# A graph attention layer on one core: the last pass of the layer norm goes from GpSimd to DVE, and one bias is computed earlier

## The chip, the cores and the metric

The kernel runs on one core of a Trainium2 chip. The metric is the device time of one execution in microseconds. A core has five instruction queues that run beside each other, each strictly in its own order: PE (TensorE, matmuls and transposes), DVE (VectorE), ACT (ScalarE), POOL (GpSimd) and SP (SyncE, which here issues nearly all DMAs). An engine waits at a semaphore when its next instruction says so, and everything behind that instruction on the same engine waits too.

## The reference

For 4096 nodes with 256 features, `h = x @ W.T`, `src = h @ a1`, `dst = h @ a2`. The scores are `e[i, j] = leaky_relu(src[i] + dst[j], 0.2)`, set to -9e15 where `adj[i, j] == 0`. Then `attention = softmax(e, axis=1)`, `y = x + attention @ h`, and the result is `(y - mean(y)) / sqrt(var(y) + 1e-5)` over the 256 features of each row. All in float32; `adj` is 4096 x 4096 int32, 64 MB.

## The kernel before, in words

**Tiles.** The 4096 rows are 32 tiles (NT) of 128 rows. For each tile the kernel holds a row block `e32` of 128 x 4096 scores (4 buffers, NS), makes it into attention weights, transposes those, and multiplies them with `h`. To keep float32 accuracy with fp16 matmuls, both the weights and `h` are split in a high and a low fp16 part; a tile's product is high x high, high x low and low x high.

**Prologue.** x is transposed on PE; `h` is computed in 16 pairs of tiles (`h_pair(g)`) in three PSUM buffers; ACT writes the high part of each pair (L441), DVE the low part (L585) and the column `src` of the pair (`s_columns`, L557). In between, ACT and DVE fit in the first steps of tiles 0 and 1 at fixed groups g: on DVE the masked maxima in four pieces (L515, L521) and the first low part of tile 0, `low(0, 0)` at g = 13; on ACT the leaky relu and exponential of tile 0 and its two high parts, `high(0, 0)` at g = 10 and `high(0, 1)` at g = 12.

**One tile in the main loop,** by engine:
- DVE: `penalty(t)` (L501) makes a mask from the adjacency. `masked_d(t)` (L508) adds it to `dst` into `e32`, with the row's maximum into `wmax`; it signals `v_done`.
- POOL: `exp_bias(t)` (L295, L297, L301) makes the exponential's bias of tile t from that maximum and from `s_shift`, which `shift` (L332, L334) has made of the column `src`.
- ACT: `prelu(t)` (L396), then `expo(t)` (L404) with the bias, the row sum into `den`. Then the high fp16 part: for half of the columns from PSUM after a PE transpose (`high_flipped`, L427), for the other half in the row layout (`high`, L417).
- DVE: the low parts, in the same two forms, `low_flipped` (L540) and `low` (L531).
- SP: transposing DMAs of the row-layout parts (`turn_hi`, L239; `turn_lo`, L247), the load of a later tile's adjacency, the store of a finished tile and the load of x for the addition.
- PE: `product(t)`: the high part against both parts of h (L722, L723), the low part (L728), the transposes of the next tile (`flip(t + 1)`, L707), and the flipped half (L734, L735, L736). Tile 0 and the last two tiles are turned by DMA alone, with no flipped half.
- POOL: `inv_sum(t)` (L308, L311) makes the inverse row sum; ACT's `scaled(t)` (L434) applies it to the product, giving `y`; POOL's `add_x(t)` (L318) adds x.
- DVE: `moments(t)` (L545, L549, L551) makes mean and variance and signals `veps_done`. POOL's `normalise(t)` computes the inverse root (L323) and then the whole pass over 128 x 256 (L328) into one of two output buffers, which SP stores.

**The order of each queue is written out by hand.** POOL's iteration t:
```
exp_bias(t + 1); inv_sum(t - 1); normalise(t - 5); add_x(t - 3)
```
DVE's iteration t (from 3 to 32):
```
low(t - 1); penalty(t + 1); masked_d(t + 1); low_flipped(t - 1); moments(t - 4)
```
The waits around the change: `exp_bias(t + 1)` waits for `masked_d(t + 1)`; `inv_sum(t - 1)` for the exponential of t - 1; `normalise` for `veps_done` of its tile and for the store of the tile two before it; `add_x` for `scaled` of its tile. `high(1, 0)` writes over the low rows of tile 0 and waits until those have been transposed. The shifts come in two steps: columns 0 and 1 after the first pair of h, and the other 30 after the last; `exp_bias(1)` came behind the second step, as the first thing in the loop.

Of the kernel before, what the change touches and what calls it, by code (L numbers as in the profile page):

```python
# [8 lines left out]
ALU = mybir.AluOpType  # L9
# [12 lines left out]
def gat_layer(nc, x, adj, W, a1, a2, identity, out):  # L22
    N, F = x.shape
    NT = N // P
# [10 lines left out]
    NY = 4  # L35
# [25 lines left out]
    with ctx:  # L61
# [216 lines left out]
        @block.gpsimd  # L278
        def _(pool):
            nc.gpsimd.memset(ones[:], 1.0).then_inc(consts, 1)  # L280
            nc.gpsimd.memset(powers[:, 0:1], -1.0).then_inc(consts, 1)
            nc.gpsimd.memset(powers[:, 1:2], -0.5).then_inc(consts, 1)
            nc.gpsimd.memset(powers[:, 2:3], 0.5).then_inc(consts, 1)
            pool.wait_ge(consts, 4)

            pool.wait_ge(xsq_read, 1)
            nc.gpsimd.tensor_tensor(mag2[:, 0:1], xsq_max[:], powers[:, 2:3], ALU.pow).then_inc(xroot_ready, 1)  # L287

            def exp_bias(t):
                r = t % 2  # L290
                pool.wait_ge(v_done, t + 1)
                pool.wait_ge(s_shifted, 2 if t < TP else 4)
                if t >= 2:
                    pool.wait_ge(exp_done, t - 1)
                nc.gpsimd.tensor_scalar(eb_pos[:, r:r + 1], wmax[:, t % NS:t % NS + 1], -1.0, s_shift[:, t:t + 1],  # L295
                                        ALU.mult, ALU.add).then_inc(pos_done, 1)
                nc.gpsimd.tensor_scalar(eb_neg[:, r:r + 1], wmax[:, t % NS:t % NS + 1], -ALPHA, as_shift[:, t:t + 1],  # L297
                                        ALU.mult, ALU.add).then_inc(neg_done, 1)
                pool.wait_ge(pos_done, t + 1)
                pool.wait_ge(neg_done, t + 1)  # L300
                nc.gpsimd.tensor_scalar(ebias[:, r:r + 1], eb_pos[:, r:r + 1], eb_neg[:, r:r + 1], None,  # L301
                                        ALU.min).then_inc(ebias_done, 1)

            def inv_sum(t):
                pool.wait_ge(exp_done, t + 1)
                if t >= 4:
                    pool.wait_ge(scaled_done, t - 3)
                nc.gpsimd.tensor_scalar(dsum[:, t % 2:t % 2 + 1], den[:, t % 4:t % 4 + 1], sigma[:, 0:1], None,  # L308
                                        ALU.mult).then_inc(dsum_done, 1)
                pool.wait_ge(dsum_done, t + 1)  # L310
                nc.gpsimd.tensor_tensor(rden[:, t % 4:t % 4 + 1], dsum[:, t % 2:t % 2 + 1], powers[:, 0:1],  # L311
                                        ALU.pow).then_inc(rden_done, 1)

            def add_x(t):
                r = t % NY
                pool.wait_ge(scaled_done, t + 1)
                pool.wait_ge(xr_in[t % 2], 16 * (t // 2 + 1))
                nc.gpsimd.tensor_tensor(y[:, r, :], y[:, r, :], xr[:, t % 2, :], ALU.add).then_inc(y_done, 1)  # L318

            def normalise(t):  # L320
                r = t % NY
                pool.wait_ge(veps_done, t + 1)
                nc.gpsimd.tensor_tensor(rstd[:, r:r + 1], veps[:, r:r + 1], powers[:, 1:2], ALU.pow  # L323
                                        ).then_inc(rstd_done, 1)
                pool.wait_ge(rstd_done, t + 1)
                if t >= 2:
                    pool.wait_ge(stored[t % 2], 16 * (t // 2))
                nc.gpsimd.tensor_scalar(o_sb[:, t % 2, :], y[:, r, :], mv[:, r, 0:1], rstd[:, r:r + 1],  # L328
                                        ALU.subtract, ALU.mult).then_inc(norm_done, 1)

            def shift(cols):
                nc.gpsimd.tensor_scalar(s_shift[:, cols], s_col[:, cols], -1.0, SHIFT, ALU.mult, ALU.add  # L332
                                        ).then_inc(s_shifted, 1)
                nc.gpsimd.tensor_scalar(as_shift[:, cols], s_col[:, cols], -ALPHA, SHIFT, ALU.mult, ALU.add  # L334
                                        ).then_inc(s_shifted, 1)

            pool.wait_ge(s_copied, 1)
            shift(slice(0, TP))
            exp_bias(0)
            pool.wait_ge(s_copied, NP)  # L340
            shift(slice(TP, NT))
            pool.wait_ge(sigma_ready, 1)
            for t in range(NT):
                if t + 1 < NT:
                    exp_bias(t + 1)
                if t >= 1:
                    inv_sum(t - 1)
                if t >= 5:
                    normalise(t - 5)
                if t >= 3:  # L350
                    add_x(t - 3)
            inv_sum(NT - 1)
            normalise(NT - 5)
            for t in range(NT - 3, NT):
                normalise(t - 1)
                add_x(t)
            normalise(NT - 1)

        @block.scalar
        def _(act):  # L360
# [77 lines left out]
            for g in range(NP):  # L438
                act.wait_ge(h_ready, g + 1)
                hp = tp[g % RC].rearrange("p (t f) -> p t f", t=TP)[:, :, 0:F]  # L440
                nc.scalar.activation(h_hi[:, g * TP:(g + 1) * TP, :], hp, ACT.Copy, scale=sigma[:, 0:1]  # L441
                                     ).then_inc(hhi_done, 1)
                if g == 4:
                    prelu(0)
                elif g == 7:
                    expo(0)
                elif g == 10:
                    high(0, 0)
                elif g == 12:
                    high(0, 1)  # L450
            prelu(1)
            expo(1)
# [15 lines left out]
        def _(dve):  # L468
# [35 lines left out]
            def masked_d(t):  # L504
                dve.wait_ge(mask_done, t + 1)
                if t >= NS:
                    dve.wait_ge(ebias_done, t - NS + 1)
                nc.vector.tensor_tensor_reduce(  # L508
                    out=e32[:, t % NS, :], in0=mask[:], in1=d_row[:], scale=1.0, scalar=-3e38, op0=ALU.add,
                    op1=ALU.max, accum_out=wmax[:, t % NS:t % NS + 1]).then_inc(v_done, 1)  # L510
# [23 lines left out]
            def low_flipped(t):  # L534
                r = t % NE
                for u in range(FLIPS[t]):
                    k = flips_to(t - 1) + u
                    at = DC + u * FC
                    dve.wait_ge(phi_done, k + 1)
                    nc.vector.tensor_tensor(eT[:, 2 * r + 1, at:at + FC], tp[k % RC], eT[:, 2 * r, at:at + FC],  # L540
                                            ALU.subtract).then_inc(plo_done, 1)

            def moments(t):
# [3 lines left out]
                if t >= NY:  # L547
# [3 lines left out]
                nc.vector.tensor_scalar(veps[:, t % NY:t % NY + 1], mv[:, t % NY, 1:2], EPS, None, ALU.add  # L551
                                        ).then_inc(veps_done, 1)

            def s_columns(g):
                dve.wait_ge(h_ready, g + 1)
                hs = tp[g % RC].rearrange("p (t f) -> p t f", t=TP)[:, :, F]
                nc.vector.tensor_copy(s_col[:, g * TP:(g + 1) * TP], hs).then_inc(s_copied, 1)  # L557
# [23 lines left out]
            for g in range(NP):  # L581
                dve.wait_ge(hhi_done, g + 1)
                if g:
                    s_columns(g)
                nc.vector.scalar_tensor_tensor(  # L585
                    out=h_lo[:, g * TP:(g + 1) * TP, :],
                    in0=tp[g % RC].rearrange("p (t f) -> p t f", t=TP)[:, :, 0:F], scalar=sigma[:, 0:1],
                    in1=h_hi[:, g * TP:(g + 1) * TP, :], op0=ALU.mult, op1=ALU.subtract).then_inc(hlo_done, 1)
                if g == 0:
                    dve.wait_ge(drow_copied, NG)  # L590
                if g < 4:
                    masked_d_piece(0, g)
                elif g == 4:
                    masked_d_max(0)
                elif g == 5:
                    penalty(1)
                elif 7 <= g < 11:
                    masked_d_piece(1, g - 7)
                elif g == 11:
                    masked_d_max(1)  # L600
                elif g == 13:
                    low(0, 0)
            low(0, 1)
            penalty(2)
# [5 lines left out]
            for t in range(3, NT + 1):  # L610
                for k in range(TURNS[t - 1]):
                    low(t - 1, k)
                if t + 1 < NT:
                    penalty(t + 1)
                    masked_d(t + 1)
                low_flipped(t - 1)
                if t >= 4:
                    moments(t - 4)
            for t in range(NT - 3, NT):
                moments(t)  # L620

        @block.tensor
        def _(pe):
# [143 lines left out]
```

## Time and profile before

| | |
|---|---|
| time, median of 3 runs | 472.14 us (470.93 to 474.74) |
| the profiled execution | 474.07 us, its span 472.2 us |
| busy, of the span | PE 443.0 us (94%), DVE 415.7 (88%), ACT 391.5 (83%), POOL 347.3 (74%) |
| the chain that ended last, by engine | DVE 52%, issue 23%, PE 11%, DMA 5%, POOL 4%, ACT 3% |
| costliest POOL groups | L328 145.7 us in 32, L318 110.5 us in 32 |
| longest waits on POOL's work | DVE L545 on L318 17.7 us, ACT L404 on L301 7.6 us |

The span is the time from the first to the last instruction on record; the execution's own time has a little more around it. Busy counts the time in which an engine has an instruction running, and for POOL that includes time in which the instruction stands still inside. PE's matmuls are pipelined, so a single one shows 0.27 us where the next follows after 0.11.

### The profile page before, as it was taken

How to read it: one execution, taken by the hardware profiler on the slowest of the kernel's cores; microseconds unless marked ns; L12 is line 12 of the kernel's file. 1: busy time of each engine (PE TensorE's matmuls, PEld its weight loads, DVE VectorE, ACT ScalarE, POOL GpSimd, SP SyncE). 2: the span in 40 equal slices, each digit the busy share in tenths (PEclk: the TensorE clock that was granted, in tenths of full speed). 3: DMA queues.
4: the chain of work that ended last, by engine and by line, in shares of the span. 5: the costliest groups of instructions: out<-in, count | busy, mean ns of one | idle time of the engine just before them, and what ended most of it. 6: DMA issues, size and time to landing. Idle time of an engine off the chain costs nothing.

```text
span 472.2 us, 9366 instructions
## 1 busy us (share of the span) xinstructions
PE 443.0 (94%) x3812; PEld 398.0 (84%) x3812; DVE 415.7 (88%) x416; ACT 391.5 (83%) x262; POOL 347.3 (74%) x269
## 2 busy tenths in 40 slices
PE   5988984999999999999999999999999999989993
PEld 4976773998999999998999988888999988879883
DVE  4966984999999999999999999999999999998401
ACT  2935755999999999999999999999999998998600
POOL 0000054281399999999999999999999999999725
PEclk9999897999999999999999999999999999999998
DMA  7991085999999999999999999999999999997971
GB/s 247 402 416 54 17 154 202 261 268 274 286 289 285 287 265 266 264 271 269 257 280 292 272 262 267 267 302 271 287 268 285 285 268 264 251 232 156 192 154 45
DMA packets 164650, 117.33 MB, mean 248 GB/s; under 512 B 147840, under 2 KB 160512, under 8 KB 160512
## 3 DMA queue, kind: packets, MB, share of 16 engines
q1 hardware_dynamic: 163920, 116.67, 95.8%
q8 instruction: 30, 0.49, 0.4%
q10 hardware_dynamic: 688, 0.07, 0.1%
q14 instruction: 12, 0.10, 0.1%
HBM read 75.83 MB, written 4.19 MB: 169 GB/s over the span
## 4 chain that ended last, share of the span: by engine, by line
DVE 52%; issue 23%; PE 11%; DMA 5%; POOL 4%; ACT 3%; SPq 2%; POOLq 0%; DVEq 0%; ACTq 0%
DVE e L508 24%; DVE mask L501 12%; DVE eT L540 10%; DMA eT<-rows 2%; PE ps L660 2%; DVE stats L545 2%; PE ps L647 2%; DMA a<-in_L_gnn_a_dram 1%; DMA out_dram<-o_sb 1%; PE ps L707 1%; PE ps L674 1%; SPq L247 1%; DVE mv L549 1%; POOL eb_neg L297 1%; POOL eb_pos L295 1%
## 5 line engine op out<-in xcount | busy, mean ns | idle before, releaser
L328 POOL TENSOR_SCALAR o_sb<-y,mv,rstd 128x256 f32<-128x256 f32 x32 | 145.7, 4552 | 13.9 <-DMA out_dram<-o_sb 10.7
L508 DVE CUSTOM_DVE_ANT_0 e<-mask,d_row 128x4096 f32<-128x4096 bf16 x30 | 136.6, 4553 | 1.0
L722 PE MATMUL ps<-h_hi,eT 128*128 128x256 f16 x560 | 124.0, 273 | 5.5 <-DMA eT<-rows 5.3
L396 ACT ACTIVATE e<-e,s_col 128x4096 f32<-128x4096 f32 x32 | 119.0, 3718 | 11.3 <-DVE wmax L508 9.8
L735 PE MATMUL ps<-h_lo,eT 128*128 128x256 f16 x464 | 126.5, 273 | 0.0
L736 PE MATMUL ps<-h_hi,eT 128*128 128x256 f16 x464 | 126.5, 273 | 0.0
L734 PE MATMUL ps<-h_hi,eT 128*128 128x256 f16 x464 | 126.5, 273 | 0.0
L404 ACT ACTIVATE e<-e,ebias 128x4096 f32<-128x4096 f32 x32 | 118.8, 3712 | 7.6 <-POOL ebias L301 7.6
L723 PE MATMUL ps<-h_lo,eT 128*128 128x256 f16 x560 | 124.0, 272 | 0.0
L318 POOL TENSOR_TENSOR y<-y,xr 128x256 f32<-128x256 f32 x32 | 110.5, 3455 | 0.0
L531 DVE TENSOR_TENSOR rows<-e,rows 128x2048 f16<-128x2048 f32 x33 | 76.5, 2319 | 12.9 <-ACT rows L417 12.8
L501 DVE TENSOR_SCALAR mask<-e 128x4096 bf16<-128x4096 int32 x32 | 73.4, 2293 | 0.8 <-POOL mag L287 0.8
L540 DVE TENSOR_TENSOR eT<-ps,eT 128x1024 f16<-128x1024 f32 x58 | 68.0, 1213 | 1.6 <-ACT eT L427 1.6
L722 PEld LDWEIGHTS ps<-h_hi,eT 128*128 128x128 f16 x560 | 54.7, 98 | 14.7 <-issue 6.3
L728 PE MATMUL ps<-h_hi,eT 128*128 128x256 f16 x560 | 66.4, 273 | 0.0
L427 ACT CAST eT<-ps 128x1024 f16<-128x1024 f32 x58 | 55.8, 1015 | 11.0 <-PE ps L707 10.7
L707 PE MATMUL ps<-ident,e 128*128 128x128 f32 x464 | 57.1, 278 | 6.9 <-ACT e L404 6.9
L417 ACT CAST rows<-e 128x2048 f16<-128x2048 f32 x33 | 63.2, 1914 | 0.1
L728 PEld LDWEIGHTS ps<-h_hi,eT 128*128 128x128 f16 x560 | 54.9, 98 | 6.3
L723 PEld LDWEIGHTS ps<-h_lo,eT 128*128 128x128 f16 x560 | 54.7, 98 | 6.2
L707 PEld LDWEIGHTS ps<-ident,e 128*128 128x128 f32 x464 | 53.0, 144 | 7.6 <-ACT e L404 7.2
L736 PEld LDWEIGHTS ps<-h_hi,eT 128*128 128x128 f16 x464 | 45.4, 98 | 5.2
(74 smaller groups left out, 422.8 us busy)
## 6 DMA issues: line engine op xcount, KB each, us to landing
e<-in_adj_dram SPq DMA_DIRECT2D x32, 2048.0 KB, 8.9
eT<-in_x_dram SPq DMA_DIRECT2D x8, 512.0 KB, 9.0
xr<-in_x_dram SPq DMA_DIRECT2D x32, 128.0 KB, 7.9
out_dram<-o_sb SPq DMA_DIRECT2D x32, 128.0 KB, 8.3
eT<-rows SPq DMA_TRANSPOSE x66, 5.2
w_sb<-in_L_gnn_W_dram SPq DMA_DIRECT2D x1, 256.0 KB, 3.5
ident<-in_identity_dram ACTq DMA_DIRECT2D x1, 64.0 KB, 6.6
eT<-d_row SPq DMA_TRANSPOSE x4, 4.9
```

What stands on the lines that cost most here:

```text
L328: nc.gpsimd.tensor_scalar(o_sb[:, t % 2, :], y[:, r, :], mv[:, r, 0:1], rstd[:, r:r + 1], ALU.subtract, ALU.mult).then_inc(norm_done, 1)
L396: nc.scalar.activation(w, w, ACT.Prelu, bias=s_col[:, t:t + 1], alpha=ALPHA).then_inc(prelu_done, 1)
L404: nc.scalar.activation(w, w, ACT.Exp, bias=ebias[:, t % 2:t % 2 + 1], accum_out=den[:, t % 4:t % 4 + 1]).then_inc(exp_done, 1)
L501: nc.vector.tensor_scalar(mask[:], e32[:, t % NS, :].bitcast(i32), 0.0, -BIG, ALU.is_equal, ALU.mult).then_inc(mask_done, 1)
L508: nc.vector.tensor_tensor_reduce(out=e32[:, t % NS, :], in0=mask[:], in1=d_row[:], scale=1.0, scalar=-3e38, op0=ALU.add, op1=ALU.max, accu ...
L540: nc.vector.tensor_tensor(eT[:, 2 * r + 1, at:at + FC], tp[k % RC], eT[:, 2 * r, at:at + FC], ALU.subtract).then_inc(plo_done, 1)
L722: nc.tensor.matmul(sums, hiT[:, j, :], h_hi[:, j, :], start=(j == 0), stop=False)
L723: nc.tensor.matmul(sums, hiT[:, j, :], h_lo[:, j, :], start=False, stop=False)
L728: last = nc.tensor.matmul(sums, loT[:, j, :], h_hi[:, j, :], start=False, stop=(j == NT - 1))
L734: nc.tensor.matmul(sums, hiT[:, j, :], h_hi[:, j, :], start=False, stop=False)
L735: nc.tensor.matmul(sums, hiT[:, j, :], h_lo[:, j, :], start=False, stop=False)
L736: last = nc.tensor.matmul(sums, loT[:, j, :], h_hi[:, j, :], start=False, stop=(j == NT - 1))
```

## The change

POOL's `normalise(t)` is cut in two. The inverse root stays on POOL as `root(t)`, in the same place of POOL's queue. The pass that subtracts the mean and multiplies by the inverse root is the same instruction on DVE, as DVE's own `normalise(t)`, with a wait for the root; in DVE's iteration t it stands for tile t - 5 between `masked_d(t + 1)` and `low_flipped(t - 1)`, and at the end one follows each of the last moments. Besides, `exp_bias(1)` goes ahead of the shifts of the other 30 columns, and in the prologue `high(0, 0)`, `high(0, 1)` and `low(0, 0)` go to g = 8, 9 and 12 (from 10, 12 and 13).

```diff
 # POOL
-            def normalise(t):
+            def root(t):
                 r = t % NY
                 pool.wait_ge(veps_done, t + 1)
                 nc.gpsimd.tensor_tensor(rstd[:, r:r + 1], veps[:, r:r + 1], powers[:, 1:2], ALU.pow
                                         ).then_inc(rstd_done, 1)
-                pool.wait_ge(rstd_done, t + 1)
-                if t >= 2:
-                    pool.wait_ge(stored[t % 2], 16 * (t // 2))
-                nc.gpsimd.tensor_scalar(o_sb[:, t % 2, :], y[:, r, :], mv[:, r, 0:1], rstd[:, r:r + 1],
-                                        ALU.subtract, ALU.mult).then_inc(norm_done, 1)
...
             shift(slice(0, TP))
             exp_bias(0)
+            exp_bias(1)
             pool.wait_ge(s_copied, NP)
             shift(slice(TP, NT))
             pool.wait_ge(sigma_ready, 1)
             for t in range(NT):
-                if t + 1 < NT:
+                if 1 <= t < NT - 1:
                     exp_bias(t + 1)
                 if t >= 1:
                     inv_sum(t - 1)
                 if t >= 5:
-                    normalise(t - 5)
+                    root(t - 5)
                 if t >= 3:
                     add_x(t - 3)
...
 # ACT, in the prologue
-                elif g == 10:
+                elif g == 8:
                     high(0, 0)
-                elif g == 12:
+                elif g == 9:
                     high(0, 1)
...
 # DVE
+            def normalise(t):
+                r = t % NY
+                dve.wait_ge(rstd_done, t + 1)
+                if t >= 2:
+                    dve.wait_ge(stored[t % 2], 16 * (t // 2))
+                nc.vector.tensor_scalar(o_sb[:, t % 2, :], y[:, r, :], mv[:, r, 0:1], rstd[:, r:r + 1],
+                                        ALU.subtract, ALU.mult).then_inc(norm_done, 1)
...
-                elif g == 13:
+                elif g == 12:
                     low(0, 0)
...
                 if t + 1 < NT:
                     penalty(t + 1)
                     masked_d(t + 1)
+                if t >= 5:
+                    normalise(t - 5)
                 low_flipped(t - 1)
                 if t >= 4:
                     moments(t - 4)
+            normalise(NT - 4)
             for t in range(NT - 3, NT):
                 moments(t)
+                normalise(t)
```

## Rows read from the trace of the kernel before

**Rows 1.** the windows view: busy us (instructions) of PE, PEld, DVE, ACT, POOL; then PEclk, DMA
```profile
200.00:300.00 100.00, 99.36 (x908) 89.89 (x907) 99.10 (x78) 94.56 (x59) 96.83 (x67) 1.00 1.08 274
```

**Rows 2.** timeline of DVE, one steady tile: start us, us, engine, line, operation, tile
```profile
261.01 2.29 DVE L531 TENSOR_TENSOR rows<-e,rows 128x2048 f16<-128x2048 f32 x1
...
270.05 2.35 DVE L540 TENSOR_TENSOR eT<-ps,eT 128x1024 f16<-128x1024 f32 x2
...
273.06 2.29 DVE L531 TENSOR_TENSOR rows<-e,rows 128x2048 f16<-128x2048 f32 x1
```

**Rows 3.** timeline of PE, the low-part matmuls of two tiles that follow each other
```profile
260.54 1.91 PE L728 MATMUL ps<-h_hi,eT 128*128 128x256 f16 x16
...
272.76 1.91 PE L728 MATMUL ps<-h_hi,eT 128*128 128x256 f16 x16
```

**Rows 4.** instructions by line: shapes, xcount | busy us, mean ns | idle before
```profile
L328 POOL TENSOR_SCALAR o_sb<-y,mv,rstd 128x256 f32<-128x256 f32 x32 | 145.7, 4552 | 13.9 <-DMA out_dram<-o_sb 10.7
...
L501 DVE TENSOR_SCALAR mask<-e 128x4096 bf16<-128x4096 int32 x32 | 73.4, 2293 | 0.8 <-POOL mag L287 0.8
...
L545 DVE BATCH_NORM_STATS2 stats<-y 128x6 f32<-128x256 f32 x32 | 13.2, 414 | 17.7 <-POOL y L318 17.7
...
L551 DVE TENSOR_SCALAR veps<-mv 128x1 f32<-128x1 f32 x32 | 4.9, 154 | 1.1
```

**Rows 5.** timeline of POOL at the start, tile 1's bias
```profile
65.37 4.38 POOL L295 TENSOR_SCALAR eb_pos<-wmax,s_shift 128x1 f32<-128x1 f32 x1
```

**Rows 6.** timelines of ACT and of PE at the start
```profile
63.53 3.70 ACT L396 ACTIVATE e<-e,s_col 128x4096 f32<-128x4096 f32 x1
74.79 3.71 ACT L404 ACTIVATE e<-e,ebias 128x4096 f32<-128x4096 f32 x1 [7.56 <-POOL ebias L301]
...
64.53 0.28 PE L722 MATMUL ps<-h_hi,eT 128*128 128x256 f16 x1 [1.63 <-DMA eT<-rows]
...
78.64 3.59 PE L707 MATMUL ps<-ident,e 128*128 128x128 f32 x16 [6.95 <-ACT e L404]
```

**Rows 7.** timeline of DVE at the start, low parts of tiles 0 and 1
```profile
65.22 2.28 DVE L531 TENSOR_TENSOR rows<-e,rows 128x2048 f16<-128x2048 f32 x1
...
80.55 2.29 DVE L531 TENSOR_TENSOR rows<-e,rows 128x2048 f16<-128x2048 f32 x1 [6.35 <-ACT rows L417]
```

**Rows 8.** DMAs that write eT, 40 to 120 us
```profile
DMA to landing us min/median/max: 4.3/4.6/6.1
```

**Rows 9.** timelines of DVE and of POOL over one early iteration
```profile
116.45 2.29 DVE L531 TENSOR_TENSOR rows<-e,rows 128x2048 f16<-128x2048 f32 x1
...
125.33 0.08 DVE L508 DVE_READ_ACCUMULATOR2_ANT wmax<- 128x1 f32 x1
...
128.35 2.29 DVE L531 TENSOR_TENSOR rows<-e,rows 128x2048 f16<-128x2048 f32 x1
...
125.53 0.27 POOL L295 TENSOR_SCALAR eb_pos<-wmax,s_shift 128x1 f32<-128x1 f32 x1 [9.29 <-DVE wmax L508]
...
126.67 0.29 POOL L308 TENSOR_SCALAR dsum<-den,sigma 128x1 f32<-128x1 f32 x1 [0.16 <-issue]
...
127.58 0.55 POOL L323 TENSOR_TENSOR rstd<-veps,powers 128x1 f32<-128x1 f32 x1
```

**Rows 10.** timelines of SP, PE and POOL at the end
```profile
442.71 2.17 SPq L239 DMA_TRANSPOSE eT<-rows  x1
444.93 3.45 SPq L239 DMA_TRANSPOSE eT<-d_row  x1
...
461.29 3.66 PE L728 MATMUL ps<-h_hi,eT 128*128 128x256 f16 x32
...
468.82 1.23 POOL L328 TENSOR_SCALAR o_sb<-y,mv,rstd 128x256 f32<-128x256 f32 x1
```

**Rows 11.** timelines of DVE and of POOL where an addition meets a low part
```profile
103.97 2.87 DVE L531 TENSOR_TENSOR rows<-e,rows 128x2048 f16<-128x2048 f32 x1
...
103.97 0.73 POOL L318 TENSOR_TENSOR y<-y,xr 128x256 f32<-128x256 f32 x1
```

More of the change, by code:

```diff
@@ L352, in _ @@
             inv_sum(NT - 1)
-            normalise(NT - 5)
+            root(NT - 5)
             for t in range(NT - 3, NT):
-                normalise(t - 1)
+                root(t - 1)
                 add_x(t)
-            normalise(NT - 1)
+            root(NT - 1)
         @block.scalar
```

## The prediction, made before the changed kernel ran

> **What bounds the kernel now.** I read by stage first. In the middle of the span DVE and PE are both busy 99% of the time [rows 1], so shares alone don't say which of them sets the pace, and a microsecond added to either may count. The timelines of one tile do. DVE starts its difference of the high parts (L531) every 12.05 us, and nothing between two of them is idle [rows 2]. PE starts the same group of a tile (L728) every 12.22 us [rows 3]. So PE is the slower by 0.2 us a tile and carries a small backlog to the end, and DVE has no room at all: whatever is added to its queue lengthens its period, and after 0.2 us of it DVE is the bound.
>
> GpSimd looks heavy (the pass that the change moves, L328, takes 4.55 us on average, [rows 4]), but the same pass takes 1.23 us at the end, where DVE is quiet [rows 10]. It is mostly locked out by DVE, not working. So the gain to be had from moving it is not 4.55 us a tile. What matters is who waits for GpSimd.
>
> **Part 1, tile 1's bias earlier: a gain of 6.7 us.** Before, GpSimd reaches tile 1's bias only after the shifts of all columns, at 65.37, just as DVE runs long instructions: its first step, on one column, takes 4.38 us [rows 5], and the next one as long. ScalarE has the leaky relu of tile 1 ready at 67.2 and starts its exponential at 74.79, after 7.56 us idle, and PE stands 6.95 us before the transposes of tile 1, which then take 3.59 us where later ones take about 1.9 [rows 6]. With the bias early it is done before the relu, since tile 1's maximum comes while PE still computes h. The exponential then runs from 67.2 to 71.0.
>
> The next thing that is late is the high part of tile 1: it overwrites the low rows of tile 0, so it waits for their transposes. The second low part of tile 0 starts at 65.22 now [rows 7]; with the first one a step earlier the queue ahead of it is 0.7 to 0.9 us shorter, and it ends at about 66.6. A transpose lands 4.6 us after its issue, at most 6.1 in this stretch [rows 8]: 71.2 to 72.7. The copy takes 1.9, so DVE's low part of tile 1 can start at 73.1 to 74.6 where it started at 80.55 [rows 7]: 6.0 to 7.4 us earlier, I take 6.7. The two high parts of tile 0, which ScalarE does two and three groups earlier, let PE start the first product up to 1.63 us sooner, which is its wait for their transposes now [rows 6]; PE then stands for the exponential of tile 1 instead, so I count nothing for it. If that cover were gone, 1.63 us would be the most it is worth.
>
> **Part 2, the subtraction and multiplication on DVE: 3.4 us more per tile.** Here the order of the two queues decides. In iteration t, DVE now does: low parts of t-1, penalty and masked maximum of t+1, then normalise(t-5), then the flipped low parts and the moments. It waits for the root of tile t-5. In iteration t GpSimd does: exp_bias(t+1), inv_sum(t-1), then root(t-5), then the addition of x. And exp_bias(t+1) waits for the masked maximum of t+1, which is the instruction just ahead of normalise on DVE. So the root can't be done early, although its input is a whole iteration old: GpSimd begins the chain when the maximum is written, and DVE stands still until the sixth instruction of that chain is through. Behind the waiting normalise stand on DVE the flipped low parts, the moments and the next low part, for which PE, GpSimd and the transposes wait.
>
> The length of that wait is in the trace of before. The maximum of one tile is written at 125.41 (125.33 and 0.08); the first bias step starts at 125.53 and the root ends at 127.58 + 0.55 = 128.13 [rows 9]. That is 2.72 us, of which 0.16 is an unexplained gap that a steady iteration does not have: 2.54 to 2.56 without it. I take 2.54, with 2.72 as the upper bound; below it nothing reduces it, because DVE, being idle, does not lock GpSimd out.
>
> The instruction itself has no row on DVE. Below: DVE's two-operation pass over 4096 columns takes 2.29 us and the same over one column 0.15, so 256 columns would take 0.15 + 256/4096 x 2.14 = 0.29 us. Above: the statistics over the same 256 columns take 0.41 [rows 4]. I take 0.29, as it is the same operation on data in the same memory.
>
> Then GpSimd's addition of x. It is next in GpSimd's queue, its inputs are old, and it starts as the root ends, just ahead of normalise. When the two met before, at 103.97, the addition took 0.73 and DVE's L531 took 2.87 instead of 2.29, so 0.58 was lost [rows 11]. I charge normalise the same 0.58. (The Trainium skill, SBUF: State Buffer, section "Who interferes with whom", says that the one of the two that issues second is blocked fully until the first ends; by that rule the loss would be about 0.70 and the total some 3 us more. The row shows less, so the sum keeps 0.58.) Bounds: nothing, if this operation doesn't meet the addition, and 0.73.
>
> Against this stands what DVE gets back. The iteration with no pass of GpSimd beside its masked maximum took 128.35 - 116.45 = 11.90 us [rows 9], against 12.05 [rows 2]. New period: 11.90 + 2.54 + 0.58 + 0.29 = 15.3 us. PE needs 12.2 of it, ScalarE 11.4 (94.56% of 12.05, [rows 1, 2]), so DVE is the bound alone and PE's backlog is gone.
>
> **The sum.** The first iteration with a normalise is the one whose maximum was written at 125.41; it now comes at 125.41 - 6.7 = 118.7. The last maximum, that of tile 31, is 25 iterations later: 118.7 + 25 x 15.3 = 501.2.
>
> From there to the end: wait, normalise, flipped low parts and moments 3.4 + 3.0 (270.05 to 273.06 in [rows 2]); the two low parts of tile 30, 2 x 2.2, to 10.8; their last transpose is issued by 13.3 (an issue takes 2.2 to 3.5, [rows 10]), and I allow 0.9 for SP's store and load of x behind it; the two transposes of tile 31's high part are issued one after the other, 2.2 us apart [rows 10], and the second lands 5.2 later (an estimate between 4.6 and 6.1, [rows 8]), at 21.6. PE, with nothing queued, then does tile 31's 96 matmuls in three thirds of 3.5 us (32 take 3.66 to the last one's end, [rows 10]): 32.1. PE ended at 461.29 + 3.66 = 464.95 before, and the span at 472.2: 7.3 us. In that tail the last pass of GpSimd takes 1.23 [rows 10], which becomes 0.29, and the last addition stood behind another such pass, of which I count 1.0 as saved; the new tail is 5.3. Span: 501.2 + 32.1 + 5.3 = 538.6 us.
>
> Against this execution's own 472.2 that is +66.4. The profiled execution took 474.07, 1.9 us above the median of the runs (472.14); the difference carried to the median gives **539 us**.
>
> **The rivals.**
> 1. *The addition does not delay normalise.* For: the pass of GpSimd beside the masked maximum costs DVE only 0.15 us a tile, though it runs about 1 us into it. Period 14.7, last maximum at 487.5, end near 525.
> 2. *No gain at the start,* because the transposes of tile 0's low rows are the bound there: 539 + 6.7 = 546. Against it: the second low part of tile 0 ended at 67.5 and the copy that waits for its transposes ran just ahead of 80.55 [rows 7], far more than a landing apart.
> 3. *The wait is hidden (faster).* If the root came before the masked maximum ended, DVE would pay 0.3 us a tile and get 0.15 back; PE at 12.22 would stay the bound, and the start's 6.7 and the tail's 2.0 would be kept: about 463.5. For it: the root's input is ready an iteration earlier. Against it: GpSimd's queue is in order and exp_bias(t+1) stands ahead. It decides by one number, the idle time in front of normalise: under 0.2 us this rival holds, at 2.5 the forecast does.
> 4. *PE's clock.* PE would now stand about 3 us in each tile (15.3 - 12.2). The trace shows a long stand followed by 16 transposes at 3.59 us instead of 1.9 [rows 6]. One such stretch a tile adds 1.7, less than the 3 spare; it costs at most twice that in the tail. Only if PE ran slow for most of every tile would it become the bound, above 550.
> 5. *Nothing moves,* if the bias gain and the added work cancel within 1%; that needs a wait of about 0.2 us a tile, which no row suggests.
>
> **How the numbers follow.** Chances: forecast (534 to 548) 0.55, rival 1 (521 to 531) 0.25, rival 2 0.07, rival 3 0.05, rival 4 0.05, rival 5 0.03. The gap of 0.16 in every iteration would add 4 us, the bounds of the landing time 0.7 either way; these are in the forecast's own range. The range of 8 in 10 takes rivals 1 and 2 in: 520 to 551. About 1% is what a measurement can tell from no change: faster 0.05, the same 0.03, slower 0.92.
>
> **What would show it.** In the timeline of DVE: an idle time of about 2.5 us ahead of each normalise, released by GpSimd's root, 26 times; normalise at about 0.9 us (0.3 if rival 1 holds); DVE's period at 15.3. GpSimd's busy time falls far below 347 us. PE waits at its flipped products for DVE. At the start, tile 1's bias before 62 us and its exponential at 67. Were the idle time ahead of normalise near zero, the reading of the two queues would be wrong, and with it the sign.

## The result, and the profile after

The changed kernel takes 546.46 us (median of 4 runs, 544.95 to 546.99) against 471.53 us for the kernel before, which has one run more here than in the table above: a ratio of 1.157, with a 95% interval of 1.152 to 1.162. The profiled execution has a span of 545.2 us, 73.0 more than before. The forecast was 539 us, with a range of 520 to 551.

The first part of the page says how busy each engine is, in us and as a share of the span.

```profile
PE 466.6 (86%) x3812; PEld 407.7 (75%) x3812; DVE 434.2 (80%) x448; ACT 391.2 (72%) x262; POOL 111.9 (21%) x237
```

GpSimd's busy time has fallen from 347 to 112 us, DVE's has risen by only 18.5. PE and DVE, at 94% and 88% before, are at 86% and 80%. No engine is full, which points at a wait that all of them share. The timelines of DVE and then of GpSimd (POOL) over one steady tile show it; the columns are start in us, duration in us, engine, line, operation, tile, and in brackets the idle time just before with what ended it.

```profile
290.87 0.08 DVE L504 DVE_READ_ACCUMULATOR2_ANT wmax<- 128x1 f32 x1
293.53 0.81 DVE L555 TENSOR_SCALAR o_sb<-y,mv,rstd 128x256 f32<-128x256 f32 x1 [2.57 <-POOL rstd L323]
294.26 2.34 DVE L536 TENSOR_TENSOR eT<-ps,eT 128x1024 f16<-128x1024 f32 x2
...
297.26 2.29 DVE L527 TENSOR_TENSOR rows<-e,rows 128x2048 f16<-128x2048 f32 x1
...
312.54 2.29 DVE L527 TENSOR_TENSOR rows<-e,rows 128x2048 f16<-128x2048 f32 x1
...
291.07 0.27 POOL L295 TENSOR_SCALAR eb_pos<-wmax,s_shift 128x1 f32<-128x1 f32 x1 [12.15 <-DVE wmax L504]
...
292.94 0.55 POOL L323 TENSOR_TENSOR rstd<-veps,powers 128x1 f32<-128x1 f32 x1
293.46 0.73 POOL L318 TENSOR_TENSOR y<-y,xr 128x256 f32<-128x256 f32 x1
```

The masked maximum of a tile is written at 290.95. DVE then stands 2.57 us, until GpSimd's root has ended, and the pass takes 0.81 us. On GpSimd the first step of the next tile's bias starts at 291.07, and the root is the sixth instruction from there. From one L527 (the line that was L531, [rows 2]) to the next are 15.28 us, where there were 12.05. The waits of the whole span, in us, how often, and the longest:

```profile
DVE o_sb L555 <- POOL rstd L323: 68.4, 28, 2.8
...
PE ps L715 <- DVE eT L536: 51.8, 26, 2.8
...
ACT e L400 <- POOL ebias L301: 5.5, 1, 5.5
```

The wait ahead of the pass is the first line. PE's new wait, 51.8 us, is at the transposes of the next tile (L715, before L707). The second half of them needs a PSUM buffer that DVE empties in the flipped low parts, and those stand right behind the pass in DVE's queue. The windows view of 120 to 400 us gives busy us and instructions of PE, its weight loads, DVE, ACT and POOL, then the granted clock, the DMA share and GB/s:

```profile
120.00:400.00 280.00, 243.68 (x2072) 213.01 (x2069) 229.48 (x182) 211.18 (x132) 53.30 (x132) 0.95 0.86 226
```

DVE is busy for 229 of 280 us, and the granted clock of PE is 0.95 where it was 1.00 in [rows 1].

### The profile page after: what moved, and what is told of

Its sections match the earlier page's. It is cut to its first block, busy times and chain, and to the rows that moved or that the text cites. A ratio compares the mean times of both kernels' runs of the same rounds, so it can differ in the third digit from the quotient of the medians.

```text
span 545.2 us, 9367 instructions
## 1 busy us (share of the span) xinstructions
PE 466.6 (86%) x3812; PEld 407.7 (75%) x3812; DVE 434.2 (80%) x448; ACT 391.2 (72%) x262; POOL 111.9 (21%) x237
## 4 chain that ended last, share of the span: by engine, by line
issue 40%; DVE 33%; POOL 10%; PE 9%; ACT 3%; DMA 3%; SPq 1%; POOLq 0%; DVEq 0%; ACTq 0%
DVE eT L536 12%; DVE mask L497 12%; PE ps L682 4%; POOL rstd L323 3%; DVE e L504 3%; POOL eb_pos L295 2%; POOL eb_neg L297 2%; DVE stats L541 2%; POOL ebias L301 1%; POOL dsum L308 1%; PE ps L668 1%; DVE rows L527 1%; PE ps L655 1%; DMA eT<-rows 1%; DVE mv L545 1%
## 5 line engine op out<-in xcount | busy, mean ns | idle before, releaser
L742 PE MATMUL ps<-h_hi,eT 128*128 128x256 f16 x464 | 133.8, 288 | 2.0 <-DVE eT L536 2.0
L504 DVE CUSTOM_DVE_ANT_0 e<-mask,d_row 128x4096 f32<-128x4096 bf16 x30 | 132.8, 4426 | 1.0
L743 PE MATMUL ps<-h_lo,eT 128*128 128x256 f16 x464 | 133.2, 287 | 0.0
L744 PE MATMUL ps<-h_hi,eT 128*128 128x256 f16 x464 | 132.7, 286 | 0.0
L730 PE MATMUL ps<-h_hi,eT 128*128 128x256 f16 x560 | 125.6, 275 | 5.8 <-DMA eT<-rows 3.6
L731 PE MATMUL ps<-h_lo,eT 128*128 128x256 f16 x560 | 125.6, 275 | 0.0
L715 PE MATMUL ps<-ident,e 128*128 128x128 f32 x464 | 66.9, 293 | 54.8 <-DVE eT L536 51.8
L715 PEld LDWEIGHTS ps<-ident,e 128*128 128x128 f32 x464 | 55.3, 149 | 61.8 <-DVE eT L536 58.0
L295 POOL TENSOR_SCALAR eb_pos<-wmax,s_shift 128x1 f32<-128x1 f32 x32 | 12.7, 397 | 372.0 <-DVE wmax L504 343.2
L555 DVE TENSOR_SCALAR o_sb<-y,mv,rstd 128x256 f32<-128x256 f32 x32 | 24.3, 760 | 79.4 <-POOL rstd L323 68.4
L527 DVE TENSOR_TENSOR rows<-e,rows 128x2048 f16<-128x2048 f32 x33 | 75.6, 2292 | 1.1 <-ACT rows L413 1.1
L736 PE MATMUL ps<-h_hi,eT 128*128 128x256 f16 x560 | 66.4, 273 | 0.1
L730 PEld LDWEIGHTS ps<-h_hi,eT 128*128 128x128 f16 x560 | 55.2, 99 | 13.3 <-issue 3.5
L736 PEld LDWEIGHTS ps<-h_hi,eT 128*128 128x128 f16 x560 | 54.6, 98 | 6.8 <-DMA eT<-rows 0.6
L742 PEld LDWEIGHTS ps<-h_hi,eT 128*128 128x128 f16 x464 | 48.2, 104 | 9.6 <-DVE eT L536 2.3
```

Of the source, the lines that this page charges most:

```text
L504: nc.vector.tensor_tensor_reduce(out=e32[:, t % NS, :], in0=mask[:], in1=d_row[:], scale=1.0, scalar=-3e38, op0=ALU.add, op1=ALU.max, accu ...
L715: last = nc.tensor.transpose(tp[k % RC][:, b * P:(b + 1) * P], e32[:, t % NS, at + b * P:at + (b + 1) * P], ident[:])
L730: nc.tensor.matmul(sums, hiT[:, j, :], h_hi[:, j, :], start=(j == 0), stop=False)
L731: nc.tensor.matmul(sums, hiT[:, j, :], h_lo[:, j, :], start=False, stop=False)
L736: last = nc.tensor.matmul(sums, loT[:, j, :], h_hi[:, j, :], start=False, stop=(j == NT - 1))
L742: nc.tensor.matmul(sums, hiT[:, j, :], h_hi[:, j, :], start=False, stop=False)
```

## The experiments

Two questions were left by the result. Is the lost time the wait for the root, and is it the order of the queues that makes the wait? And why did the end come 6.6 us of span later than the sum said?

**1. The root ahead of the bias.**

```diff
 # POOL's loop, in the changed kernel
+                if t >= 5:
+                    root(t - 5)
                 if 1 <= t < NT - 1:
                     exp_bias(t + 1)
                 if t >= 1:
                     inv_sum(t - 1)
-                if t >= 5:
-                    root(t - 5)
```

> The changed kernel with one move: in GpSimd's loop root(t - 5) stands ahead of exp_bias(t + 1) and inv_sum(t - 1). Theory A (order of the queues: DVE waits because the root stands behind steps that start only when the masked maximum is written): the root is done before that maximum, DVE's idle time ahead of the pass falls from 2.57 us to under 0.1, the pass takes 0.41, DVE's period falls from 15.28 to about 12.3 us, and the median to 465 to 471 us. Theory B (the pass itself is too much for DVE, and the wait only shows where the lost time is put down): the wait turns up elsewhere and the time stays above 530 us.

Measured: 471.77 us, ratio to the kernel before 0.998 (0.994 to 1.002). The timeline of DVE, then of POOL:

```profile
281.54 0.41 DVE L555 TENSOR_SCALAR o_sb<-y,mv,rstd 128x256 f32<-128x256 f32 x1
...
284.88 2.29 DVE L527 TENSOR_TENSOR rows<-e,rows 128x2048 f16<-128x2048 f32 x1
...
297.10 2.29 DVE L527 TENSOR_TENSOR rows<-e,rows 128x2048 f16<-128x2048 f32 x1
...
285.03 4.38 POOL L323 TENSOR_TENSOR rstd<-veps,powers 128x1 f32<-128x1 f32 x1 [0.62 <-DVE veps L547]
```

The same pass on the same engine at the same place now takes 0.41 us with no wait, and the period is 12.22 us, which is PE's own [rows 3]. The root, begun a period ahead, is locked out for most of 4.38 us, and nobody waits for it. So about 75 us went with the order of two steps on GpSimd; that the pass is too much for DVE is refuted. The time is 0.8 us above what was expected; experiments 6 to 8 go after the reason.

**2. The pass at the end of DVE's iteration,** GpSimd as in the changed kernel.

```diff
 # DVE's loop, in the changed kernel
-                if t >= 5:
-                    normalise(t - 5)
                 low_flipped(t - 1)
                 if t >= 4:
                     moments(t - 4)
+                if t >= 5:
+                    normalise(t - 5)
```

> The changed kernel with one move on DVE: the pass of tile t - 5 stands behind the flipped low parts and the moments, at the end of the iteration; GpSimd as in the changed kernel. Theory A: the root ends 2.6 us after the masked maximum, DVE reaches the pass after 3.0, so there is no wait; the addition of x may still take 0.2 to 0.4 us from the pass. Period 12.3 to 12.6 us, median 466 to 476 us. Theory B: above 530 us.

Measured: 471.62 us, ratio 0.999 (0.995 to 1.003). DVE, then POOL:

```profile
284.93 0.44 DVE L555 TENSOR_SCALAR o_sb<-y,mv,rstd 128x256 f32<-128x256 f32 x1
285.29 2.28 DVE L527 TENSOR_TENSOR rows<-e,rows 128x2048 f16<-128x2048 f32 x1
...
297.53 2.28 DVE L527 TENSOR_TENSOR rows<-e,rows 128x2048 f16<-128x2048 f32 x1
...
283.97 0.55 POOL L323 TENSOR_TENSOR rstd<-veps,powers 128x1 f32<-128x1 f32 x1
284.48 0.73 POOL L318 TENSOR_TENSOR y<-y,xr 128x256 f32<-128x256 f32 x1
```

The root ends at 284.52, DVE comes to the pass at 284.93 and finds it done: no wait. The addition is already 0.45 us into its 0.73 and costs the pass 0.03. The period is 12.24. Two different moves that leave the work as it is and part the root from the pass have the same effect, so it is the distance between the two that counts.

**3 and 4. Each half of the change alone.** In the third kernel the pass stays on GpSimd and only the start is edited; in the fourth the pass is on DVE and the start is as before.

```diff
 # the edits of the start: in kernel 3 they are there, in kernel 4 they are not
             exp_bias(0)
+            exp_bias(1)
...
-                elif g == 10:
+                elif g == 8:
                     high(0, 0)
-                elif g == 12:
+                elif g == 9:
                     high(0, 1)
...
-                elif g == 13:
+                elif g == 12:
                     low(0, 0)
```

> The kernel before with the edits of the start alone (tile 1's bias early, two high parts and one low part of tile 0 earlier); the pass stays on GpSimd. Theory C (the start gains 6.9 us at the low part of tile 1 and loses 4.2 again, because the bias of tile 3 now meets DVE without a gap): about 2.7 us under the kernel before, 469 us, and the trace shows two locked steps of tile 3's bias of over 4 us each. Theory D (the prediction's: 6.7 us kept): 465 us and no such steps.

> The changed kernel without the edits of the start. Theory C: about 2.7 us over the changed kernel, 549 us. Theory D: 6.7 us over it, 553 us. In both, DVE's period is 15.3 us with the wait of 2.57 us ahead of the pass.

Measured: the start alone 471.02 us, ratio 0.999 (0.996 to 1.003); the pass alone 547.84 us, ratio 1.160 (1.154 to 1.167). The timeline of POOL and then of ACT with the start alone:

```profile
84.73 4.41 POOL L295 TENSOR_SCALAR eb_pos<-wmax,s_shift 128x1 f32<-128x1 f32 x1 [7.97 <-DVE wmax L509]
89.13 4.50 POOL L297 TENSOR_SCALAR eb_neg<-wmax,as_shift 128x1 f32<-128x1 f32 x1
...
94.19 3.71 ACT L405 ACTIVATE e<-e,ebias 128x4096 f32<-128x4096 f32 x1 [5.46 <-POOL ebias L301]
```

and of DVE with the pass alone:

```profile
125.01 0.08 DVE L503 DVE_READ_ACCUMULATOR2_ANT wmax<- 128x1 f32 x1
...
143.09 0.81 DVE L554 TENSOR_SCALAR o_sb<-y,mv,rstd 128x256 f32<-128x256 f32 x1 [2.56 <-POOL rstd L323]
```

The 75 us are all in the pass. The edits of the start are worth 1.4 us either way, less than these runs can tell from nothing; of the two sizes that were expected with the start alone, 6.7 us lies far outside the interval and 2.7 just outside. The trace is clearer: with the start alone, both steps of tile 3's bias are locked for over 4 us and ScalarE waits 5.46 us behind them. With the pass alone the first maximum ahead of a pass is written at 125.09, against 122.74 in the changed kernel: 2.35 us of the start's gain are left there.

**5. The root one place earlier,** between the bias and the inverse sum.

```diff
 # POOL's loop, in the changed kernel
                 if 1 <= t < NT - 1:
                     exp_bias(t + 1)
+                if t >= 5:
+                    root(t - 5)
                 if t >= 1:
                     inv_sum(t - 1)
-                if t >= 5:
-                    root(t - 5)
```

> The changed kernel with root(t - 5) between exp_bias(t + 1) and inv_sum(t - 1) on GpSimd: the root still starts behind the masked maximum, but two steps sooner. Theory A (the length of the chain ahead of the root sets the wait): the idle time ahead of the pass falls from 2.57 to about 1.65 us; the addition of x no longer stands next to the pass, so the pass takes 0.4 to 0.7 instead of 0.81; period 13.9 to 14.2 us, median 512 to 520 us. Were the wait an all-or-nothing matter, or only a symptom: 471 or 546 us.

Measured: 512.45 us, ratio 1.084 (1.078 to 1.089). DVE:

```profile
291.56 0.41 DVE L555 TENSOR_SCALAR o_sb<-y,mv,rstd 128x256 f32<-128x256 f32 x1 [1.65 <-POOL rstd L323]
...
294.91 2.29 DVE L527 TENSOR_TENSOR rows<-e,rows 128x2048 f16<-128x2048 f32 x1
...
308.87 2.29 DVE L527 TENSOR_TENSOR rows<-e,rows 128x2048 f16<-128x2048 f32 x1
```

The wait is 1.65 us, the pass 0.41, the period 13.96. The gain of 1.32 us a tile is the 0.92 that the root came sooner and the 0.40 that the pass no longer loses, as the addition now comes two instructions behind the root. 26 such tiles make 34.3 us, and the time fell by 34.0. The wait is thus neither a symptom nor all or nothing: it is as long as the chain ahead of the root. PE's wait at the transposes is shorter with it, at most 1.5 us a tile, and the granted clock from 120 to 400 us is 1.00 again.

**6 to 8. The start's lost gain.** In three kernels, `low_flipped(1)` goes behind `masked_d(3)`, so that DVE works on PSUM while GpSimd makes tile 3's bias; beside that work GpSimd's bias steps took 0.27 us in the steady tiles.

```diff
 # DVE, ahead of its loop
             low(1, 0)
-            low_flipped(1)
             penalty(3)
             masked_d(3)
+            low_flipped(1)
```

> The changed kernel with root(t - 5) first in GpSimd's loop, and at the start of DVE's loop low_flipped(1) moved behind masked_d(3), so that DVE reads PSUM while GpSimd makes tile 3's bias. Theory C (tile 3's bias was locked out): its steps take 0.3 us each, ScalarE no longer waits 5.5 us for it, DVE not 5.3 us, and the median falls 3 to 5 us under the same kernel without this move, to about 468. Theory F (PE's own waits take over): no change, 471 to 472.

> The kernel before, with the edits of the start and low_flipped(1) behind masked_d(3); the pass stays on GpSimd. Theory C: about 3 us under the edits of the start alone, 468. Theory F: 471. Against the kernel with the root first and the same start it tells whether the pass is worth anything on DVE: PE is the bound in both, so the difference should be under 2 us.

> The changed kernel with the pass at the end of DVE's iteration, and low_flipped(1) behind masked_d(3). Theory C: 3 to 5 us under the same kernel without this move, about 467. Theory F: no change, 471 to 472.

Measured: with the root first 464.00 us, ratio 0.981 (0.977 to 0.986); with the pass on GpSimd 466.48 us, 0.986 (0.981 to 0.991); with the pass at the end 463.71 us, 0.982 (0.977 to 0.987). DVE, POOL and ACT of the first of these:

```profile
82.64 2.35 DVE L536 TENSOR_TENSOR eT<-ps,eT 128x1024 f16<-128x1024 f32 x2
...
93.83 2.35 DVE L536 TENSOR_TENSOR eT<-ps,eT 128x1024 f16<-128x1024 f32 x2
...
117.28 0.08 DVE L504 DVE_READ_ACCUMULATOR2_ANT wmax<- 128x1 f32 x1
...
83.16 0.26 POOL L295 TENSOR_SCALAR eb_pos<-wmax,s_shift 128x1 f32<-128x1 f32 x1
83.41 0.26 POOL L297 TENSOR_SCALAR eb_neg<-wmax,as_shift 128x1 f32<-128x1 f32 x1
...
88.80 3.70 ACT L400 ACTIVATE e<-e,ebias 128x4096 f32<-128x4096 f32 x1
```

The bias steps of tile 3 lie beside the flipped low parts of tile 1 (82.64) and take 0.26 us, its exponential starts at 88.80 instead of 94.44, and DVE begins the flipped low parts of tile 2 at 93.83 instead of 99.17 in the changed kernel. The first maximum ahead of a pass is written at 117.36 instead of 122.74. Measured each against the kernel before beside it, the move made the three kernels 1.3 to 1.7% faster than without it, some 6 to 8 us where 3 to 5 were expected; the intervals, half a per cent either way, leave open how much more it is. How the gain reaches the end is not shown in full. With the root first, PE's waits between 80 and 460 us fell by the move from 9.2 us to 3.4, and the spans differ by 8.3. But only 1.1 us of it is a wait for DVE just behind the lock; most of the others are waits for transposing DMAs as late as 422 us, and with the pass on GpSimd PE's waits did not fall (4.4 and 4.6 us).

The kernels with the root first and with the pass last beat both the kernel before and the changed one, the first of them by 1.9%, with an interval of 1.4 to 2.3%. Against the same start with the pass on GpSimd they are 2.5 and 2.8 us shorter, which these intervals do not separate. So nothing shows that the pass itself is better off on DVE; the gain that these runs show is the start's.

**9. What the pass costs by itself.**

```diff
 # DVE, in the kernel with the root first, behind the first 28 passes
+                nc.vector.tensor_scalar(wide[:], w_sb[:].rearrange("p b k -> p (b k)"), mv[:, r, 0:1],
+                                        rstd[:, r:r + 1], ALU.subtract, ALU.mult)
+                nc.vector.tensor_scalar(plain[:], w_sb[:, 0, :], 0.5, 2.0, ALU.subtract, ALU.mult)
```

> The kernel with the root first, and on DVE behind each of the first 28 passes two more instructions of the same two operations whose results nobody reads: one over 512 columns with the same per-partition operands, one over 256 columns with constants in their place. It is a ruler for the pass of 0.41 us, which the prediction priced at 0.29 from DVE's mask over 4096 columns (constants, 0.52 ns a column). If the per-partition operands make the pass run at half that rate: 512 columns take about 0.67, and 256 with constants 0.29. If the pass has a higher fixed cost at the same rate: 512 take about 0.54 and 256 with constants 0.29. If float32 data to float32 make the difference, not the operands: the constants take 0.41 too.

This kernel has a single run, and of its time of 482.81 us nothing is concluded. Groups of instructions by line: shapes, count, busy us, mean ns:

```profile
L560 DVE TENSOR_SCALAR wide<-w_sb,mv,rstd 128x512 f32<-128x512 f32 x28 | 15.1, 541 | 0.0
...
L557 DVE TENSOR_SCALAR o_sb<-y,mv,rstd 128x256 f32<-128x256 f32 x32 | 13.1, 410 | 10.5 <-DMA out_dram<-o_sb 9.2 <-POOL rstd L325 1.3
...
L562 DVE TENSOR_SCALAR plain<-w_sb 128x256 f32<-128x256 f32 x28 | 8.0, 286 | 0.0
```

Constants and 256 columns: 0.29 us, the figure that the prediction took for the pass. Per-partition operands and 256 columns: 0.41. With 512 columns: 0.54, so 256 more cost 0.13 us, the mask's rate [rows 4]. The two per-partition operands add a fixed 0.12 us to the instruction and leave its rate alone. (The Trainium skill, VectorE: DVE Perf Modes, section "Mode 2×_2P — use both read ports for one tensor", says that an operation with scalars on float32 in SBUF gives two results a cycle; from the 0.96 GHz that the page names, an estimate for 256 columns is 0.13 us. The rows agree, with 0.13.)

## Why the prediction was right, and where it was not

**The wait: right.** The prediction read it out of the two queues: the root stands behind a bias that itself waits for the instruction just ahead of the pass. 2.54 us were forecast, 2.57 measured, and the 0.16 us gap of [rows 9] came once, in the first such tile (2.75), as assumed. The rest of DVE's period came to 11.90 us (15.28 less 2.57 and 0.81), as taken. Experiments 1, 2 and 5 show the cause: taking the distance away removes the loss, and shortening the chain shortens it in step.

**The pass: two terms mis-sized, which cancel by luck.** Its own cost was put at 0.29 us from the mask of [rows 4] and is 0.41: the nearest row ran with constants, and the two per-partition operands cost 0.12. The loss to the addition was put at 0.58 from [rows 11] and is 0.40. The two meet as foretold, and in the tail both cases stand next to each other, DVE first, then POOL:

```profile
534.21 0.81 DVE L555 TENSOR_SCALAR o_sb<-y,mv,rstd 128x256 f32<-128x256 f32 x1 [0.67 <-POOL rstd L323]
...
536.92 0.41 DVE L555 TENSOR_SCALAR o_sb<-y,mv,rstd 128x256 f32<-128x256 f32 x1 [1.17 <-DMA out_dram<-o_sb]
...
534.14 0.73 POOL L318 TENSOR_TENSOR y<-y,xr 128x256 f32<-128x256 f32 x1
```

The pass at 534.21 begins 0.07 us behind the addition and takes 0.81, the next one has no addition beside it and takes 0.41. By the rule of the Trainium skill (SBUF — State Buffer, "Who interferes with whom": the second is blocked until the first ends) it would have lost about 0.66, an estimate from these rows. By its record it ended 0.15 us behind the addition, sooner than its 0.41 would allow had it begun only then. The measurement decides; whether the addition stopped blocking before the end of its record is not shown. Rival 1, that the two don't touch, falls. (Its own sum has a slip: 25 periods of 14.7 us from 118.7 end at 486.2, not 487.5.) Together the terms were put at 0.87 and are 0.81, and so the period came to 15.28 where 15.3 was forecast.

**The start: the step that failed.** Its first part held: the exponential of tile 1 starts at 66.81, where 67.2 was forecast, and the low part of tile 1 at 73.64, 6.9 us earlier than in [rows 7] (forecast: 6.7). The step "it now comes at 125.41 - 6.7 = 118.7" carried that gain through the masked maxima of tiles 3 to 6 without asking what the earlier DVE would run into. DVE, POOL and ACT of the changed kernel:

```profile
73.64 2.29 DVE L527 TENSOR_TENSOR rows<-e,rows 128x2048 f16<-128x2048 f32 x1 [0.74 <-ACT rows L413]
...
84.84 2.29 DVE L527 TENSOR_TENSOR rows<-e,rows 128x2048 f16<-128x2048 f32 x1
...
99.17 2.35 DVE L536 TENSOR_TENSOR eT<-ps,eT 128x1024 f16<-128x1024 f32 x2 [5.34 <-ACT eT L423]
...
84.97 4.41 POOL L295 TENSOR_SCALAR eb_pos<-wmax,s_shift 128x1 f32<-128x1 f32 x1 [7.96 <-DVE wmax L504]
89.38 4.50 POOL L297 TENSOR_SCALAR eb_neg<-wmax,as_shift 128x1 f32<-128x1 f32 x1
...
66.81 3.71 ACT L400 ACTIVATE e<-e,ebias 128x4096 f32<-128x4096 f32 x1
...
94.44 3.71 ACT L400 ACTIVATE e<-e,ebias 128x4096 f32<-128x4096 f32 x1 [5.48 <-POOL ebias L301]
```

Before, DVE waited 0.92 us for ScalarE ahead of its low part of tile 2, and GpSimd made the bias of tile 3 in that gap, as DVE and POOL of the kernel before show:

```profile
92.70 2.29 DVE L531 TENSOR_TENSOR rows<-e,rows 128x2048 f16<-128x2048 f32 x1 [0.92 <-ACT rows L417]
...
91.89 0.27 POOL L295 TENSOR_SCALAR eb_pos<-wmax,s_shift 128x1 f32<-128x1 f32 x1 [15.33 <-DVE wmax L508]
```

Now that low part is ready when DVE comes to it, at 84.84. DVE runs on, GpSimd's two steps are locked for 4.41 and 4.50 us, ScalarE waits 5.48 us for the bias, and DVE stands at 99.17 for what ScalarE makes. It is the very lock that the change took away for tile 1, moved to tile 3. The rows of the changed kernel that carry the sum, of DVE, PE and the windows view:

```profile
122.66 0.08 DVE L504 DVE_READ_ACCUMULATOR2_ANT wmax<- 128x1 f32 x1
...
504.71 0.08 DVE L504 DVE_READ_ACCUMULATOR2_ANT wmax<- 128x1 f32 x1
...
527.43 0.27 PE L730 MATMUL ps<-h_hi,eT 128*128 128x256 f16 x1 [2.18 <-DMA eT<-d_row]
...
536.08 3.66 PE L736 MATMUL ps<-h_hi,eT 128*128 128x256 f16 x32
...
527.00:541.00 14.00, 12.31 (x96) 10.11 (x96) 2.97 (x9) 0.47 (x1) 2.46 (x4) 0.88 0.58 134
```

The first maximum ahead of a pass is written at 122.74, not 118.7: it is 4.0 us late, and of the gain of 6.7 us 2.7 are left. Experiments 6 to 8 take the lock away by moving one step of DVE, and in the first of them the same maximum comes at 117.36, ahead of the forecast: this shows the cause. Rival 2, no gain at the start, was closer in size, but by another way than the transposes it named.

**The tail: 3 us short.** From the last maximum (504.79, forecast 501.2) to the end of PE's work were 34.9 us instead of 32.1. The last product began 22.6 us behind the maximum, 1.0 later than the sum had it. Its 96 matmuls took 12.3 us instead of 10.5: the granted clock from 527 to 541 us is 0.88, so the chip ran part of them at the lower of its two levels (1.2 and 2.4 GHz), after PE had stood 2.2 us. The prediction named this price in rival 4 but did not put it into the sum. The four differences, +4.0 at the start, -0.4 over 25 periods, +2.8 and +0.2 in the tail, make the 6.6 us between 538.6 and 545.2.

**PE: right that it isn't the bound, wrong about where it waits.** It was expected at its flipped products; it waits at the transposes ahead of them, for the buffer. The prediction did not count that the second half of the transposes needs a buffer back from DVE. It changes nothing in the sum, as PE had 3 us to spare in each tile. The granted clock fell to 0.95 and not so far that PE became the bound, as rival 4 would have it.

Rival 3 (the wait is hidden, 463.5 us) fell by its own measure, 2.57 us ahead of the pass. What it describes is what experiments 1 and 2 build. Their 471.7 us are 8 us above its price. It too kept the start's whole gain, and with tile 3's lock removed 464 is measured; that the start alone is worth all of the 8 us is not shown.

## What to carry to other kernels

When an operation moves to another engine, follow what it waits for on the old one: an input that has long been ready is of no use if the step that turns it into the operand stands, in its engine's queue, behind a step that waits for the new engine. Here a two-line move in that queue was worth 75 us, the operation itself 0.41 us a tile. And where one gap in a full engine lets another engine work, an edit that closes the gap can give back a part of its gain, as here two tiles later; look for who used it.

## What the runs showed of the hardware

- A one-column step on GpSimd takes 0.27 us where DVE stands, and 0.26 beside DVE's flipped low parts, which read PSUM. Beside low part, mask and masked maximum in a row, all from SBUF to SBUF, it took over 4 us: in the changed kernel one step lasted from 84.97 to 89.38, through the low part and the mask, whose records overlap, and ended as the masked maximum began (89.37). The next one lasted 4.50 us, through the masked maximum.
- Two per-partition operands made a pass of DVE 0.12 us longer than constants did, at 256 columns, and left the rate alone (experiment 9, one run).
- A DVE pass that began 0.07 us behind an addition of GpSimd lost 0.40 us of the 0.66 that the addition still ran.
- In the changed kernel PE stood up to 2.8 us a tile at the transposes, and its granted clock from 120 to 400 us was 0.95; in kernel 5 it stood up to 1.5 us there, and the clock was 1.00.
